# One branch per engine ahead of the first expert stage, and attention's closing steps as three fills of 512 columns

### What is the reference?

```python
x = x + 0.5 * moe(layernorm(x))          # first stage
x = x + attention(layernorm(x))          # 16 heads of 8, RMS norm on q and k
x = x + 0.5 * moe(layernorm(x))          # second stage, the same weights

def moe(x):                              # D=128, 8 experts, hidden 512, top 2 of 8
    weights = softmax of the two largest router scores (x @ Wr + br)
    for i in range(8):
        h = relu((x * chosen_i) @ W1[i] + b1[i])
        out += (h @ W2[i] + b2[i]) * weights[..., i]
```

### What does the change do?

Vector, scalar and tensor engine now branch once, ahead of the first stage, and both stages and attention lie inside the branch; GpSimd and SyncE branch where they did. TensorE issues the first scores before it turns back the last tile of the first stage, and the 8 matmuls on `ident` are gone. VectorE plans and assigns phase 4 (`SOONER`) at the end of step K = 31, and places the second stage's biases in step 28. The four closing token tiles become three fills: `turn_o` after the first tile's turn, `turn_a4` after the first W1 matmuls, `wo4` after the first W2 matmuls. The norm and the routing of phase 5 begin one expert tile later.

```diff
@@ -168,7 +168,7 @@
     return items + rsqrt_of(b * BT, (b + 1) * BT)
 
 
-GATES = {(1, 12): 5}
+GATES = {(1, 0): 3, (1, 1): 4, (1, 12): 5}
 SOON = 4
 CLOSED = 24
 EARLY = 5
@@ -226,6 +226,9 @@
     return items + pick(ph) + [("count", ph, 0), ("place", ph, None)]
 
 
+SOONER = [("plan", SECOND[1].ph, None), ("assign", SECOND[1].ph, None)]
+
+
 def fast_plan():
 
 
@@ -236,12 +239,12 @@
             8: (24,), 9: (25,), 10: (26,), 11: (27,), 12: (28, 29), 13: (30,), 14: (31,)}
     norms = {0: 2, 1: 3, 5: 4, 7: 5, 13: 6, 15: 7}
     rnorms = {16: 0, 17: 1, 18: 2, 24: 3, 26: 4, 28: 5, 31: 6}
-    for K in range(NB + 4):
+    for K in range(NB):
         b, k = divmod(K, BLOCKS)
         prep = K < NB and b + 1 < BATCH
         first = BT * (b + 1)
-        evac = [("evac_o", K - 1, None)] if 1 <= K <= NB else []
-        turn_o = [("turn_o", K - 1, 2)] if 1 <= K <= NB else []
+        evac = [("evac_o", K - 1, None)] if K else []
+        turn_o = [("turn_o", K - 1, 2)] if K else []
         out = (lambda a, c: ([("turn_a", K - 4, a)], [("wo", K - 4, c)]) if K >= 4 else ([], []))
         part = norm(norms[K]) if K in norms else norm(rnorms[K], "rnorm") if K in rnorms else []
         p = [part[i:i + 1] for i in range(4)]
@@ -281,7 +284,7 @@
             if K < NB - 1:
                 items = evac + turn_o + p[0] + turn_a + p[1] + wo + p[2] + p[3]
             else:
-                items = evac + turn_o + turn_a + wo + part
+                items = evac + turn_o + turn_a + wo + part + SOONER
         if K == 20:
             items.append(("r_turn", r, 7))
         if K == 21:
@@ -304,16 +307,13 @@
         if K == 30:
             items = items[:1] + [("router", r + 5, 1)] + items[1:2] + pick(B)[:1] + items[2:] + pick(B)[1:]
             items += [("count", B, 7), ("place", B, None)]
-        if K >= NB:
-
-            n = K - 4
-            turn_o = [(kind, m, 0) for kind, m, _ in turn_o]
-            items = evac + turn_o + [("turn_a", n, 0)] * (K == NB) + [("turn_a", n + 1, 0)] * (n + 1 < NB) + [("wo", n, 0)]
-
+        if K == 28:
+            items.append(("biases", 1, None))
         steps = [step for _, _, step in items if step is not None]
         assert steps == sorted(steps), (K, items)
         plan.append(items)
-    return plan
+    n = NB - 4
+    return plan + [[("evac_o", NB - 1, None), ("turn_o", NB - 1, 0), ("turn_a4", n, 1), ("wo4", n, 2)]]
 
 
 def general_plan():
@@ -349,9 +349,9 @@
     r = SECOND[2].quads[0]
     beside = [[[("plan", 1, None), ("assign", 1, None)], [], [("plan", 2, None)], [("assign", 2, None)], [], [], [],
                [("gates", 0, None), ("gates", 1, None)], [("gates", 2, None)]],
-              [[("r_turn", r, 0)] + norm(7, "rnorm"), [("plan", 4, None), ("router", r, 0)],
-               [("r_turn", r + 1, 0), ("assign", 4, None)], [("router", r + 1, 0)], pick(5),
-               [("count", 5, 0), ("place", 5, None)], [("plan", 5, None)], [], [("assign", 5, None)], [],
+              [SOONER, [("r_turn", r, 0)] + norm(7, "rnorm")[:2], norm(7, "rnorm")[2:] + [("router", r, 0)],
+               [("r_turn", r + 1, 0)], [("router", r + 1, 0)] + pick(5)[:1], pick(5)[1:] + [("count", 5, 0)],
+               [("place", 5, None)], [("plan", 5, None)], [], [("assign", 5, None)], [],
                [("gates", 3, None), ("gates", 4, None)], [], [], [], [("gates", 5, None)]]]
     for f in range(2):
         beside[f] += [[] for _ in range(NST - len(beside[f]))]
@@ -361,7 +361,7 @@
 
 
 PREFIX = Plan(first_batch(), lambda i, kind, n: 7)
-FAST = Plan(fast_plan(), lambda i, kind, n: 6 + i % 2 if kind in ("turn_a", "wo") and n >= NB - 4 else 7, PREFIX)
+FAST = Plan(fast_plan(), lambda i, kind, n: 7, PREFIX)
 GENERAL = Plan(general_plan(), lambda i, kind, n: 6 + i % 2, PREFIX)
 _blocks, BESIDE = routes()
 
@@ -1010,7 +1010,7 @@
                     else:
                         ins.then_inc(combined, 1)
 
-            def experts(f):
+            def experts(f, pl):
 
                 def turned(n):
                     N = f * NST + n
@@ -1028,15 +1028,25 @@
                     dve.tensor_copy(ys[N % YSLOTS], bank[5][:, 0:ST].rearrange("p (j d) -> p j d", d=D))\
                         .then_inc(ys_full, 1)
 
+                closing = pl.blocks[NB + 1] if f and pl is FAST else []
+                aside(pl, closing[:1], alink)
                 turned(0)
+                aside(pl, closing[1:2], alink)
                 for n in range(NST):
                     if n + 1 < NST:
                         turned(n + 1)
                     if n:
                         rows(n - 1)
-                    aside(ROUTES, BESIDE[f][n], link)
+                    else:
+                        aside(pl, closing[2:], alink)
                     if f == 0:
+                        aside(ROUTES, BESIDE[0][n], link)
                         aside(PREFIX, PREFIX.blocks[n], link)
+                    else:
+                        if n == 1:
+                            dve.wait_ge(aux_read, len(pl.event))
+                        if n or pl is GENERAL:
+                            aside(ROUTES, BESIDE[1][n], link)
                 rows(NST - 1)
 
 
@@ -1119,6 +1129,11 @@
                         v[:, :, :, 0:DH], osum[:, :, :].unsqueeze(3).to_broadcast([P, 4, 4, DH]), ALU.mult)
                 elif kind == "turn_a":
                     ins = dve.tensor_copy(aT[:, n % 2, :], src[:, 0:P])
+                elif kind == "turn_a4":
+                    ins = dve.tensor_copy(oT[:, 0, :], src)
+                elif kind == "wo4":
+                    ins = dve.tensor_tensor(X[:, n:n + 4, :], src.rearrange("p (t d) -> p t d", d=D), X[:, n:n + 4, :],
+                                            ALU.add)
                 elif kind == "wo":
                     ins = dve.tensor_tensor(X[:, n, :], src[:, 0:D], X[:, n, :], ALU.add)
                 elif kind == "r_turn":
@@ -1215,6 +1230,9 @@
                         plan_tiles(n, link)
                     elif kind == "assign":
                         assign(n, link)
+                    elif kind == "biases":
+                        dve.wait_ge(w_again, 16 * (1 + E))
+                        place_biases(1)
                     elif kind == "gates":
                         gates(PHASES[n])
                     elif kind == "close":
@@ -1224,11 +1242,26 @@
                 alink.at = 0
 
                 dve.wait_ge(w_full, NST)
+                if pl is FAST:
+                    for items in pl.blocks[:NB + 1]:
+                        aside(pl, items, alink)
+                    return
                 for items in pl.blocks:
                     aside(pl, items, alink)
 
                 dve.wait_ge(aux_read, len(pl.event))
                 dve.sem_inc(attended, 1)
+                dve.wait_ge(w_again, 16 * (1 + E))
+                place_biases(1)
+
+            def stages(pl, at):
+
+                link.at = at
+                experts(0, pl)
+                attend(pl)
+                experts(1, pl)
+                for t in range(CLOSED, TILES):
+                    combine(1, t)
 
 
             dve.memset(bank[6], 0.0)
@@ -1293,14 +1326,8 @@
             dve.wait_ge(bias_t, 1)
             link(dve.tensor_copy(bias_cols[:, :], bank[7][:, 0:E * (HC + 1)]))
             place_biases(0)
-            experts(0)
-            branch(dve, attend)
-
-            dve.wait_ge(w_again, 16 * (1 + E))
-            place_biases(1)
-            experts(1)
-            for t in range(CLOSED, TILES):
-                combine(1, t)
+            at = link.at
+            branch(dve, lambda pl: stages(pl, at))
 
 
         @block.scalar
@@ -1322,6 +1349,10 @@
                     act.activation(wbuf[:, N % 2, 0:WUSED], weights[f][:, bass.ds(at, WUSED)], ACT.Copy)\
                         .then_inc(w_full, 1)
 
+                if f:
+                    act.wait_ge(bias_in, 2)
+                    if pl is FAST:
+                        act.wait_ge(pv_done, BT * NB)
                 fetch(0)
                 for n in range(NST):
                     N = f * NST + n
@@ -1350,6 +1381,8 @@
                     act.wait_ge(scores_full, u + 1)
                     if u >= PSLOTS:
                         act.wait_ge(pv_done, (u - PSLOTS) // 2 + 1)
+                    if u == 1:
+                        act.wait_ge(yt_full, NST)
                     if u == YFREE:
                         for k in range(YOWN, YSLOTS):
                             act.wait_ge(y_out[k], 32 * outs(0, NST, k))
@@ -1387,17 +1420,18 @@
             act.wait_ge(bias_in, 1)
             for G in FIRST:
                 gate(G)
-            experts(0)
-            branch(act, attend)
-            act.wait_ge(bias_in, 2)
-            for G in SECOND[:2]:
-                gate(G)
-            experts(1)
+
+            def stages(pl):
+                experts(0, pl)
+                attend(pl)
+                experts(1, pl)
+
+            branch(act, stages)
 
 
         @block.tensor
         def _(pe):
```

(51 more changed lines are left out.)

### What did one profiled run look like?

How to read it: one execution, slowest core, us unless ns; L and a number is a source line. 1 busy time by engine, 2 the same in 40 slices (tenths; PEclk the granted TensorE clock), 3 DMA queues, 4 the chain that set the end, 5 groups by cost and what they waited for, 6 DMA issues and landing times.

```text
span 932.8 us, 16514 instructions
## 1 busy us (share of the span) xinstructions
PE 797.6 (86%) x5445; PEld 422.7 (45%) x5445; DVE 460.4 (49%) x1739; ACT 748.7 (80%) x1019; POOL 339.2 (36%) x405
## 2 busy tenths in 40 slices
PE   3629999988688988889889888999889879999992
PEld 3527888866521222222222222222212268888881
DVE  7576322465557385323655545434443457422463
ACT  1417888845489989999999999999999947888881
POOL 3677777535601120000210002100570424775552
PEclk9999999999889999999999999999999979999996
DMA  8423433312101000000000000005111012432424
GB/s 248 116 81 87 129 90 84 114 36 68 31 19 46 2 1 1 2 1 1 2 1 2 1 1 2 1 5 177 39 53 26 30 41 59 128 92 81 149 81 136
DMA packets 65098, 52.78 MB, mean 57 GB/s; under 512 B 7846, under 2 KB 58839, under 8 KB 65008
## 3 DMA queue, kind: packets, MB, share of 16 engines
q1 hardware_dynamic: 55920, 34.73, 13.5%
q0 software_dynamic: 9088, 16.94, 5.6%
HBM read 29.56 MB, written 23.90 MB: 57 GB/s over the span
## 4 chain that ended last, share of the span: by engine, by line
PE 52%; ACT 21%; DVE 13%; issue 10%; POOL 1%; DMA 1%; ACTq 0%; SPq 0%; POOLq 0%; DVEq 0%
ACT arena L1357 21%; PE psum L1429 13%; PE psum L1442 12%; PE psum L1532 10%; PE psum L1518 4%; PE psum L1461 3%; PE psum L1494 2%; PE psum L1408 2%; PE psum L1417 2%; PE psum L1472 1%; PE psum L1489 1%; DVE oT L1051 1%; DVE X L1004 1%; POOL chosen_y L777 1%; PE psum L1467 1%
## 5 line engine op out<-in xcount | busy, mean ns | idle before, releaser
L1357 ACT ACTIVATE arena<-psum 128x1024 f32<-128x1024 f32 x512 | 474.4, 1126 | 23.9 <-PE psum L1518 23.6
L1532 PE MATMUL psum<-arena,V 128*16 128x512 f32 x2048 | 270.5, 600 | 14.4 <-DVE oT L1051 13.8
L769 POOL DMA_INDIRECT sorted_x<-XN,dest x128 | 124.4, 972 | 147.0 <-DVE dest L932 109.2
L1330 ACT ACTIVATE arena<-psum,arena 128x256 f32<-128x256 f32 x312 | 138.4, 474 | 32.2 <-PE psum L1429 32.0
L1429 PE MATMUL psum<-arena 128*128 128x256 f32 x624 | 153.1, 390 | 1.6 <-ACT arena L1322 0.9
L1442 PE MATMUL psum<-arena 128*128 128x256 f32 x624 | 150.4, 384 | 0.0
L1518 PE MATMUL psum<-weights 32*128 32x512 f16 x1024 | 101.9, 388 | 43.9 <-ACT arena L1357 38.9
L777 POOL DMA_INDIRECT chosen_y<-own,y_at x108 | 105.8, 980 | 81.2 <-DVE own L1028 56.0
L1429 PEld LDWEIGHTS psum<-arena 128*128 128x128 f32 x624 | 115.7, 196 | 16.5 <-DVE arena L1021 2.3
L1442 PEld LDWEIGHTS psum<-arena 128*128 128x128 f32 x624 | 115.0, 194 | 13.9
L786 POOL TENSOR_TENSOR sq<-qk 128x256 f32<-128x256 f32 x32 | 19.8, 618 | 221.1 <-DVE V L1105 221.1
(11 more groups left out here) (174 smaller groups left out, 761.8 us busy)
## 6 DMA issues: line engine op xcount, KB each, us to landing
xs<-sorted_x SPq DMA_DIRECT2D x78, 130.0 KB, 2.2
weights<-chosen_y SPq DMA_DIRECT2D x5, 1024.0 KB, 5.3
weights<-in_L_ffn_W_dram SPq DMA_DIRECT2D x2, 2048.0 KB, 8.9
weights<-in_L_ffn_W_dram SPq DMA_DIRECT2D x16, 256.0 KB, 6.4
sorted_x<-zeros SPq DMA_DIRECT2D x23, 130.0 KB, 5.4
X<-in_L_attn_x_dram SPq DMA_DIRECT2D x8, 256.0 KB, 4.3
sorted_x<-XN,dest POOLq DMA_INDIRECT x128, 2.3
weights<-chosen_y SPq DMA_DIRECT2D x1, 2048.0 KB, 8.4
```

Source lines behind the costliest of these rows:

```text
L769: pool.indirect_dma_start(xs_dram, bass.IndirectOffsetOnAxis(ap=dest[:, k, i:i + 1], axis=0), XN[:, i, :], None).then_inc(scattered[G.g], 16)
L1330: act.activation(hid[:, N % 2, c, :], bank[c][:, 0:ST], ACT.Relu, bias=wbuf[:, N % 2, B1_AT + c:B1_AT + c + 1]).then_inc(relu_done, 1)
L1357: act.activation(probs[:, u % PSLOTS, :], psum[:, at:at + 2, :].rearrange("p b n -> p (b n)"), ACT.Exp, scale=UNSCALE).then_inc(exp_done, 1)
L1532: mm = pe.matmul(bank[6][32 * j:32 * j + VW, :], V[:, b % 2, c, 4 * g + j, :], probs[:, u % PSLOTS, j % 2 * 512:(j % 2 + 1) * 512], start= ...
```

### What were the times without the change?

| | us |
|---|---|
| median of 3 executions (937.3 to 938.72) | 937.86 |
| the profiled execution: its own time / its span | 934.6 / 932.8 |
| busy: PE / ACT / DVE / POOL | 797.6 / 748.7 / 460.4 / 339.2 |

### Faster or slower?

Slower: a run takes 0.81% more time than it did.

| | before | after |
|---|---|---|
| median of 5 executions, us | 937.71 | 944.78 (942.87 to 947.44) |
| ratio, 95% interval | | 1.0081 (1.0056 to 1.0105) |
| span of the profiled execution, us | 932.8 | 945.6 |
| mean granted TensorE clock in it | 0.977 | 0.971 |

What follows compares the result with a forecast made beforehand. The prediction took ScalarE to bound attention and TensorE the second stage, with the change acting at the two seams; plus 1, up to 1 for the branch, minus 0.5 and plus 0.2 were summed as 0 to plus 1.5 us: 938.4 us, range 933 to 943.

Steps and rivals of the forecast that it cites:

- The branch ahead of the first stage: Start of the first stage: VectorE's branch may add up to 1 us ahead of it.
- Issuing attention's first scores before the first stage's last tile is turned back: Start of attention: last tile copied about 1 us later, fill for token tile 5 at about 256.9, plus 1 us.
- The plan of phase 4, moved to VectorE's last step of attention: End of attention: 6.6 us of plan before the evacuation; first W1 matmuls near 754.0 instead of 754.47, minus 0.5 us.
- More matmuls to close the last four token tiles: Second stage, TensorE: turn_a4 and wo4 add about 1.7 us, r_turn 0.4 shorter, 1.14 us wait gone; together about plus 0.2.
- The routing of phase 5 is a tile later, with room.: Second stage: phase 5's routing comes one tile later and has room; no size given.
- The sum: Whole kernel: about 0 to plus 1.5 us, 0.1%, no change that shows, 938.4 us.
- The strongest way to slower: TensorE idles 746 to 752.8 and after its first two scores, half clock for another 4 us in all: 942 us.

### Why was the prediction wrong?

Forecast was no visible change, 938.4 us with 933 to 943 as the range. The kernel took 944.8 us, ratio 1.0081 (1.0056 to 1.0105).

**The main cause** is two things. First, the branch of TensorE, VectorE and ScalarE between the fast code and the general one now stands ahead of the first stage, and the general path's code lies behind the compare and must be jumped over: the three engines were idle for 4.0 to 4.5 us just where the first matmuls were due, which began 3.7 us later. With the fast path's code placed right behind the compare instead, the first matmuls came at 67.33 us instead of 70.70 and the ratio was 1.0036 (1.0022 to 1.0051), 2.8 us less by medians and 4.2 by ratios. Second, the routing of the last phase was moved by one expert tile with its `pick`, VectorE's choice of two experts per token, cut in two, so that `count`, which reads it on TensorE, waited 2.03 us for VectorE and the next eight matmuls took 3.16 us instead of 1.95, most of them at half clock; with the pick in one piece, one tile ahead of the count, the ratio was 1.0026 (1.0012 to 1.0041), and the second stage 3.9 us shorter. With both and the original order of the last turn back, the ratio was 1.0002 (0.9985 to 1.0019). The traces' budget for the changed kernel is plus 3.7 us at the start, plus 1.3 up to the first work that needs the last sends, 0.1 less at the end of attention and plus 2.0 in the second stage: 6.9 us, where the medians are 7.1 apart.

Step by step:

- **The branch ahead of the first stage was put at up to 1 us, on VectorE alone.** This is the term that failed, by size: 3.7 us on the path. The trace of the kernel before showed idle time on issue at the branches ahead of attention, 1.75 us on GpSimd and 2.51 us on TensorE. There VectorE waited 6.02 us for GpSimd anyway; moved to the start of the stage, nothing covered it. It is a fetch and not the compare: six packets of the instruction queues lie in the 14 us around the start, and none once the fast code is the one that follows the compare. This agrees with the Trainium skill (Runtime: NRT & Kernel Launch, "Instruction fetch mechanics"), which says that a taken branch to a page not held makes the engine wait for a DMA of that page. Why the wait was 4.0 to 4.5 us here and 1.6 to 2.5 us ahead of attention was not tested. DMA was busier here, 0.40 of the engines' time from 64 to 70 us, against 0.05 from 246 to 253 us in the kernel before.
- **Issuing attention's first scores before the first stage's last tile is turned back (transposed, so that GpSimd can send its rows) gains nothing and costs 1 us.** Right. The first four Exps came earlier against the rest, but the third scores still waited for token tile 5, behind GpSimd's last sends; the gap ahead of the fifth Exp grew from 0.83 to 6.39 us. With the turn back put first again the fill for tile 5 came 0.96 us earlier. No run put the 8 removed matmuls back alone. The granted clock from 250 to 266 us was 0.68 and 0.79 in two traces of the kernel before, which has them, and 0.68 in the changed kernel and 0.79 with fast code first, which do not, so no effect of them shows.
- **The plan of phase 4, moved to VectorE's last step of attention, fills the gap at its end.** Right in mechanism and size: 6.7 us of plan on VectorE (756.36 to 763.09) ahead of the evacuation, and 9.54 us from the last Exp to the next stage instead of 9.67, where 0.5 us less was forecast. With the plan put back into the second stage it was 3.06 us.
- **More matmuls to close the last four token tiles, against a wait of 1.14 us that goes: about plus 0.2 us.** Wrong by sign, in the kernel's favour: with the pick whole, TensorE's work from the second stage's first matmuls to its last took 158.1 us against 160.0 before, 1.9 us less. The first W1 matmuls of the stage took 2.99 us and not 3.75, the first W2 matmuls 1.89 and not 2.65; the forecast had kept the half clock for both.
- **"The routing of phase 5 is a tile later, with room."** This step failed as well, and it had no term in the sum: the split pick cost 3.9 us. The forecast does not go through the pairs of producer and consumer. `count` on TensorE reads what the second half of `pick` on VectorE writes; before, they stood in neighbouring tiles, now in one.
- **The sum** was given as 0 to plus 1.5 us. Its terms, plus 1.0, minus 0.5, plus 0.2 and up to 1 for the branch, add up to plus 0.7 to 1.7; either is far from the 7.1 measured.
- **The strongest way to slower** was named as a clock that stays low around the start and the end of attention, 942 us. The clock did take part, but behind the new wait in tile 5, and not at those two places.

The two first traces misled on one point: 12.8 us apart, 5.9 of it within attention, where the change adds only the placing of the second stage's biases. A second trace of the kernel before was 4.1 us longer there than its first, with a granted clock of 0.94 instead of 1.00 around 340 and 450 us. The medians, 7.1 us apart, are what the change has to explain. The two traces of one kernel thus meet the full and the half level (2.4 and 1.2 GHz) in different places. Of a kernel's start the Trainium skill says the like (TensorE: Matmul & The Clock Gate, Part 1): the same kernel has more or fewer matmuls at the low level from run to run.

### What carries over to other kernels?

A far branch cost most here where three engines were about to start together: leave it where its engine waits for another anyway, and put the code that will run right behind the compare (3.4 us at the start here, 2.8 to 4.2 us in the time). When side work is moved by one slot, check every item against its reader on the other engine, since 1.5 us of VectorE work, moved into its reader's tile, cost 3.9 us on TensorE. Before traces are subtracted, compare their clocks stretch by stretch, and take a second trace where an untouched stretch differs.

### What was not expected of the hardware?

Waits of TensorE of only 2.03 and 2.59 us were followed by the half clock (8 matmuls 3.16 us for 1.95, and 1.91 for 1.05): the first in all five traces of kernels with the split pick, with 2.9 to 3.4 us for those 8 matmuls, the second in one execution of the unchanged kernel and not in the other. A far branch held three engines for 4.0 to 4.5 us; with the near side taken it was 0.77 us on VectorE and 1.14 on ScalarE, which had 0.51 there without a branch.
